# MLP weight rounding and the second block's normalisation moved within the first step; score shifts placed behind the divisions in every step

**Trace summary.** One profiled execution on the slowest core, in us unless ns is written; L12 is line 12 of the kernel. 1 busy time (PEld: TensorE's weight loads), 2 busy tenths in 40 slices (PEclk: granted clock), 3 DMA queues, 4 the chain that ended last, 5 costly groups with the idle time before them and its releaser, 6 DMA issues.

```text
span 923.5 us, 19790 instructions
## 1 busy us (share of the span) xinstructions
PE 862.2 (93%) x7500; PEld 738.1 (80%) x7500; DVE 615.7 (67%) x1606; ACT 558.9 (61%) x1025; POOL 373.5 (40%) x404
## 2 busy tenths in 40 slices
PE   5969999999999999999999999999999999999978
PEld 4747887888888788887878878787888878888867
DVE  5787585876857588585866847576584857658450
ACT  3435749375584847659386584937567493856734
POOL 3242716336181643708346171513415161332524
PEclk9968999999999999999999999999999999999989
DMA  9301012030300203030120301001010100100000
GB/s 312 87 1 46 2 41 87 1 92 1 92 2 24 69 1 92 2 92 1 47 72 2 95 2 50 1 2 49 2 50 1 50 1 2 50 1 24 2 24 23
DMA packets 32975, 36.87 MB, mean 40 GB/s; under 512 B 2224, under 2 KB 30640, under 8 KB 32880
## 3 DMA queue, kind: packets, MB, share of 16 engines
q1 hardware_dynamic: 32880, 35.60, 13.2%
HBM read 27.08 MB, written 8.52 MB: 39 GB/s over the span
## 4 chain that ended last, share of the span: by engine, by line
PE 63%; ACT 14%; DVE 12%; issue 9%; DMA 1%; POOLq 0%; POOL 0%; SPq 0%; DVEq 0%; ACTq 0%
PE bank_l L483 14%; PE bank_l L351 11%; PE bank_t L351 8%; PE bank_o L448 6%; PE bank_s L351 5%; ACT probs L911 4%; ACT hid_full L932 4%; DVE row_max L713 3%; PE bank_o L437 3%; PE bank_s L408 3%; PE bank_o L351 2%; ACT L932 2%; PE bank_o L442 2%; DVE x_attn L739 2%; PE bank_l L465 2%
## 5 line engine op out<-in xcount | busy, mean ns | idle before, releaser
L1095 POOL TENSOR_TENSOR hid_lo<-hid_full,hid_hi 128x512 fp32r<-128x512 f32 x128 | 162.8, 1298 | 56.5 <-ACT hid_hi L944 56.1
L483 PE MATMUL bank_l<-w_hi,hid_hi 128*128 128x256 f32 x480 | 146.8, 306 | 0.0
L483 PE MATMUL bank_l<-w_hi,hid_lo 128*128 128x256 f32 x480 | 134.2, 280 | 0.0
L483 PE MATMUL bank_l<-w_lo,hid_hi 128*128 128x256 f32 x480 | 134.1, 279 | 0.0
L911 ACT ACTIVATE probs<-probs 128x512 f32<-128x512 f32 x128 | 77.3, 628 | 59.9 <-DVE probs L716 59.0
L916 ACT ACTIVATE probsT<-bank_t 128x512 f32<-128x512 f32 x128 | 69.4, 592 | 70.6 <-PE bank_t L421 70.6
L713 DVE TENSOR_REDUCE row_max<-bank_s 128x8 f32<-128x512 f32 x128 | 87.2, 682 | 31.9 <-PE bank_s L408 31.4
L1058 POOL TENSOR_TENSOR rstd_m<-ve_m,half_neg 128x3 f32<-128x3 f32 (+1 forms) x32 | 23.3, 727 | 203.3 <-DVE ve_m L616 203.3
L483 PEld LDWEIGHTS bank_l<-w_hi,hid_hi 128*128 128x128 f32 x480 | 92.1, 192 | 3.1
L351 PE MATMUL bank_l<-xm_hi,w_hi 128*128 128x512 f32 x192 | 83.0, 432 | 9.1 <-ACT hid_full L932 9.1
L716 DVE TENSOR_TENSOR probs<-bank_s,row_max 128x512 f32<-128x512 f32 x128 | 88.5, 691 | 4.4
(11 more groups left out here) (142 smaller groups left out, 1955.3 us busy)
## 6 DMA issues: line engine op xcount, KB each, us to landing
x_in<-in_x SPq DMA_DIRECT2D x8, 512.0 KB, 6.9
gate_a<-gate_table SPq DMA_DIRECT2D x16, 256.0 KB, 4.0
gate_m<-gate_table SPq DMA_DIRECT2D x16, 256.0 KB, 5.2
between_layers<-x_attn SPq DMA_DIRECT2D x8, 512.0 KB, 6.0
x_in<-between_layers SPq DMA_DIRECT2D x8, 512.0 KB, 4.8
out<-x_attn SPq DMA_DIRECT2D x7, 512.0 KB, 3.3
stage<-in_w SPq DMA_DIRECT2D x2, 1024.0 KB, 9.9
early<-in_wada SPq DMA_DIRECT2D x1, 1024.0 KB, 8.1
```

Of the source, the lines that this page charges most:

```text
L483: mm = pe.matmul(bank[:, 0:D], hid[x][:, c, t * P:(t + 1) * P], w2[w][:, c, :], start=(c == x == w == 0), stop=(c == MC - 1 and x == 1))
L1095: pool.tensor_tensor(hid[1][:, c, :], hid_full[:, c % 4, :], hid[0][:, c, :].bitcast(F32), ALU.subtract).then_inc(hid_lo_done, 1)
```

**Old kernel.**

- median of 3 runs: 925.15 us (922.94 to 925.41)
- profiled execution: 925.28 us, span 923.5 us
- TensorE busy: 862.2 us, 93%
- VectorE busy: 615.7 us, 67%
- ScalarE busy: 558.9 us, 61%
- GpSimd busy: 373.5 us, 40%
- mean granted TensorE clock: 0.982

**Reference program.**

```python
sh_a, sc_a, gt_a, sh_m, sc_m, gt_m = split(silu(condition) @ Wada + bada, 6)
xm = layernorm(x, g1, be1) * (1.0 + sc_a) + sh_a
x = x + gt_a * attention(xm, Wqkv, Wproj, bproj)      # causal, softmax over 64 keys
xm = layernorm(x, g2, be2) * (1.0 + sc_m) + sh_m
x = x + gt_m * (gelu(xm @ W1 + b1) @ W2 + b2)
```

**Modification.** Three things. The load of block 1's input is issued ahead of the row constants; its statistics and normalisation run before the first step (for later blocks the statistics of three tiles move from round 2 to round 1). In the first step the rounding of W1 stands before the first exponential and that of W2 behind the second one, and GpSimd takes both remainders ahead of the first residual. In every step the shifts of round g+1 stand behind the divisions of round g, where before they stood behind the whole of round g; the shifts of the second pair stay ahead of the first divisions.

```diff
@@ sync
+            load_x(1)
             sp.dma_start(rows[:, :, :], ...)
...
-            load_x(1)
             load_pad(0)
@@ vector
             rest(0, hi_done_a, lo_done_a)
+            stats_a(1)
+            wait(dve, xnT_done_a, KT)
+            normalise_a(1)
             dve.wait_ge(zeroed, 3)
...
-                    if g == 2 and st.nxt:
+                    if g == 1 and st.nxt and n > 0:
                         for t in range(NT - 1):
                             tile_stats_a(n + 1, t)
-                    if g == 3 and st.nxt:
+                    if g == 3 and st.nxt and n > 0:
                         normalise_a(n + 1, m if st.mlp else -1, (0,))
...
+                shift(n, 2)
+                shift(n, 3)
                 for g in range(1, BS // 2 + 1):
-                    if g < BS // 2:
-                        shift(n, 2 * g)
-                        shift(n, 2 * g + 1)
-                    elif st.nxt:
+                    if g == BS // 2 and st.nxt:
                         modulate_a(*st.nxt, m)
                     divide(n, 2 * g - 2)
                     divide(n, 2 * g - 1)
+                    if g < BS // 2 - 1:
+                        shift(n, 2 * g + 2)
+                    if g < BS // 2 - 1:
+                        shift(n, 2 * g + 3)
                     if st.mlp and g > 1:
                         add_down(m, lm, bm, g - 2)
@@ scalar
+                if n == 0:
+                    weights_hi(stage_w1[0], w1, w1_loaded[0], w1_hi[0])
                 exps(n, 0)
                 exps(n, 1)
+                if n == 0:
+                    w2_rounded(0)
...
-                    if n == 0 and g == 1:
-                        weights_hi(stage_w1[0], w1, w1_loaded[0], w1_hi[0])
-                    if n == 0 and g == 2:
-                        w2_rounded(0)
@@ gpsimd
             pool.wait_ge(zeroed, 3)
+            for part in range(2):
+                rstd_attn(1, part)
...
+                if n == 0:
+                    weights_rest(stage_w1[0], w1, w1_hi[0], w1_lo[0])
+                    w2_rest(0)
                 residual(n, l, b, "a", (0, 1))
...
-                if st.nxt:
+                if st.nxt and n > 0:
                     for part in range(2):
                         rstd_attn(n + 1, part)
-                if n == 0:
-                    weights_rest(stage_w1[0], w1, w1_hi[0], w1_lo[0])
-                    w2_rest(0)
```

More of the change, by code:

```diff
@@ L854, in afterwards @@
                 def afterwards(g):
-                    if g == 2 and st.nxt:
+                    if g == 2 and st.nxt and n > 0:
                         tile_stats_a(n + 1, NT - 1)
```

**Estimate beforehand.** TensorE, busy 93% of the span, was taken to bound the kernel; 16 us from the steps plus 10 from the first step make 26, less 2 for reappearing stalls: 925.15 - 24 = 901 us, range 893 to 913.

**Outcome.** The edit saved 3.9% of the run time.

The changed kernel takes 888.95 us (median of 4 runs, 887.21 to 889.36), the kernel before 925.28 us beside it (median of 4): ratio 0.9609, 95% interval 0.9589 to 0.963, about 36 us less.

What follows compares the result with a forecast made beforehand.

Steps and rivals of the forecast that it cites:

- The wait per step: TensorE's transposes of the normalised attention output wait for VectorE's divisions behind the last two shifts; about 16 us gained over fourteen steps.
- no later wait takes the gain back: Steps after the first: no later wait was seen that would take back the about 16 us gained by moving the shifts.
- The first step, sized at 10 us: First step: slowed normalisation 6.1 us too long, scores' wait of 1.77 and transposes' wait of 2.07 go; together about 10 us.
- The collision: First step: GpSimd's weight remainder runs beside the second block's normalisation, three tiles taking 7.19 us instead of 1.05.
- The later landing of the weights and their earlier rounding on ScalarE: First step: weights land under 2 us later, nothing waits; rounding (2.01 and 1.99 us) fits ScalarE's idle time and ahead of copies.
- The allowance of 2 us for stalls that reappear: Whole kernel: 2 us taken off the 26 us sum for stalls that come back, leaving 24 us of gain.
- The case feared: Early remainders and rounding delay the first step by 5 us, division waits return as projection waits: 929 us; slower 0.02.

**Why the prediction was right in direction and wrong in size.**

Forecast were 901 us with a range of 893 to 913; measured were 888.95. The direction and both places of the gain were right; both terms of the sum were too small, the one per step (16 us) because it was read from printed waits, the one of the first step (10 us) because it put TensorE's clock at nothing. The main cause of the outcome: two shifts (a reduce and a subtract each, 2.7 us together) stood on VectorE ahead of the divisions of round 3, and TensorE, the bound of the kernel, waited for those divisions in every step. With the shifts' place changed alone, the kernel took 899.25 us instead of 924.35: 25.1 of the 36 us.

- **The wait per step, sized at 16 us over fourteen steps, measured about 22.5.** I took the sum of TensorE's printed waits, 19.0 us less the first step's 3.0. That sum counts the time until the first of two transposes starts. The second waits again for the second division (the pair lasts 0.77 us instead of 0.38), and between values product and projection 1.98 us were lost where 1.40 was printed. A step of layer 0 went from 54.50 to 52.43 us, one of layer 1 from 53.44 to 52.02; that makes 20.4 us between the end of the second step and the last one, and about 2.1 in the second step. With the shifts moved in all steps but the first, the kernel took 902.06 against 924.35 us. This is the first mis-sized term, by about 6 us.
- **That no later wait takes the gain back** held but for one step. In the step that takes the second layer's MLP weights, round 3 ends earlier, so that the next block's normalisation, before just behind GpSimd's remainders, now falls among them. VectorE's three tiles take 3.08 us instead of 1.05 and TensorE waits 1.92 us instead of 0.77 for them; behind that wait the clock falls too, to 0.57 from 478 to 482 us, where it was at 1.00 at the same place before. The step grew from 54.90 to 55.60 us where its neighbours shrank by 2.05 and 1.26. Timeline of the changed kernel there, and the row of its clock:

```profile
471.90 4.87 POOL L1089 TENSOR_TENSOR w_lo<-stage,w_hi 128x1024 fp32r<-128x1024 f32 x2
...
474.48 3.08 DVE L622 TENSOR_SCALAR xn<-x_in,mv_a,rstd_a 128x256 f32<-128x256 f32 x3
...
477.62 0.95 PE L337 MATMUL bank_s<-ident,xn 128*128 128x128 f32 x6 [1.92 <-DVE xn L622]
```
```profile
478.00:482.00 4.00, 3.84 (x25) 3.38 (x23) 3.50 (x7) 0.77 (x2) 0.00 (x0) 0.57 0.00 0
```

- **The first step, sized at 10 us, measured 13.7 at the start of the second block's QKV, and about 1.9 more in the second step** (4.0 us from there to GpSimd's next reciprocal deviation, the mark that ends the second step, where the like steps behind it gained 2.07). The sum was of waits alone: 6.1 us of slowed normalisation, 1.77 us of a wait for the scores and 2.07 of a wait for a division. It left out TensorE's clock, granted at 0.50 to 0.70 from 46 to 75 us and at 1.00 after the change. That this costs time of its own was shown on the kernel before with nothing moved: with 35 idle products in TensorE's waits the clock stayed up, the QKV of the second block began 4.95 us earlier, and the time from there to the mark that ends the second step was 55.36 instead of 57.36 us. Most of these 2.0 us are a second fall of the clock, behind a wait of 1.40 us for a division at 120 us: with the old place of the shifts but all first-step moves, the clock was full when the QKV began, fell again behind the same wait (0.57 from 113 to 117 us), and the same stretch took 56.81 us. By medians the kernel with the idle products gained only 2.9 us, so the clock is worth between 3 and 7 us. This is the second mis-sized term, and the page's clock line showed the fall beforehand. The two parts, 22.5 and 15.6 us, make up the 38.1 us between the profiles.
- **The collision** of normalisation and remainders in the first step was read rightly (7.19 us for three tiles, 1.05 when GpSimd is free), but it isn't a sum of two cures. Beside the moved shifts, moving the weights alone brought 892.53 us, moving the normalisation alone 889.83, both 888.95: either ends the slow normalisation, and the early normalisation alone stands within a microsecond of all. Nor do shifts and first-step moves simply add: alone they brought 25.1 and 6.3 us, together about 36. With either alone the clock fell deeply in the first step (0.77 on average from 46 to 68 us with the first-step moves alone, 0.68 with the shifts alone); with the shifts and one of the two other moves it fell for a few microseconds (0.92 in both cases), and with all three it didn't fall.
- **The later landing of the weights and their earlier rounding on ScalarE** delayed nothing, as forecast: the first exponential came at 32.89 us after, 33.42 before.
- **The allowance of 2 us for stalls that reappear** was of the right order, and the figures above are net of such stalls: the step with the second layer's weights lost the gain of its neighbours and 0.70 us more, and TensorE's wait for the last division of the first step grew from 0.95 to 1.86 us. The case feared, that early remainders and rounding delay the first step by 5 us and the kernel takes 929 us, did not happen. With the normalisation left in its place the residuals behind GpSimd's remainders did hold TensorE up (1.43 us once), so the mechanism exists, at a small size.

The Trainium skill, page "SBUF — State Buffer", section "Who interferes with whom", says that GpSimd and VectorE share one pair of SBUF ports as an exclusive lock. A VectorE instruction contends for it in a two-port mode, or with two SBUF inputs beside a GpSimd instruction that reads SBUF; whoever issues first keeps the pair for the whole instruction. The traces agree: a normalised tile took up to 2.48 us beside remainders of about 2.4 us each (0.41 otherwise), the two-input sum 1.73 instead of 0.42, while the shifts, whose 512-wide input is in PSUM, kept their 0.69 us beside the same remainders.

**What to carry to other kernels.**

In a queue with a fixed order, put what the bounding engine waits for first and work not yet due behind it; price such a wait by the distance between the same marks in successive steps, not by the printed wait, which ends at the first instruction of a group. Wherever the page's clock line dips, add the dip to the value of removing the waits there: here it was worth 3 to 7 us beside the waits. After a reordering, look for steps in which the work that came forward now meets GpSimd's long instructions, and for a fall of the clock behind the wait that this makes.

**What the runs showed of the hardware that was not expected.**

35 products that nobody reads, put into TensorE's waits in the first step, made the kernel before faster (921.85 against 924.76 us, ratio 0.9952 to 0.9984). The gain varied by run, between 918.47 and 925.22 us with mean clocks of 0.996 to 0.987. The kernel before varied likewise: on one chip its fastest run took 922.83 us at a mean clock of 0.983, its slowest 928.15 us at 0.978. The Trainium skill, page "TensorE: Matmul & The Clock Gate", section "What's actually happening", says that TensorE's clock is gated by how busy it has been, between 1.2 and 2.4 GHz; the trace agrees: ahead of the fall at about 48.5 us TensorE had idled 1.77 us before the scores, and the same products took 1.92 us in that round against 1.05 in the round before.
